# Shared experts, last routing and tile table of a mixture-of-experts layer put into one block after the attention; slot renumbering put into the routed experts

## What was changed

The attention's pipeline now ends after the step beyond its last batch. One new block holds what the six further steps did for the last two pairs, the tile table, the filling with zeros and the shared experts, interleaved by hand on each engine; the counts, the gate and the identity stay in SBUF. Loads of `zT_rows` and `x1` wait only on the stores that they need. The tile table holds one value per tile, its first row; the expert is that value divided by the region's size. The low parts of `h` are made by DVE in the first 14 of the 28 positions and by POOL after that. `move_slots` goes to DVE in 26 steps of the routed experts, on 112 partitions x 2048 elements where it was 128 x 1792; its load and store go to the routed stage, whose first 32 steps are written out.

```diff
-def attention_pipeline(eng, nb, step, last):
+def near(n, nb):
+
+    return lambda k: Batch(0, n + k) if 0 <= n + k < nb else None
+
+
+def attention_pipeline(eng, nb, step):
...
-    for n in range(nb - 4, nb + last):
+    for n in range(nb - 4, nb + 1):
...
-                attention_pipeline(sp, NB, step, TAIL)
-                sp.dma_start(counted, next_slot[0:1, :]).then_inc(counts_stored, 16)
-                for stored_, value in ((zT_stored, NB // 2), (slots_stored, NB), (counts_stored, 1)):
-                    sp.wait_ge(stored_, 16 * value)
-
-            @block.gpsimd
-            def _(pool):
+                return step
+
+            @block.sync
+            def _(sp):
+                attention_pipeline(sp, NB, sync_parts(sp))
...
+        wide.close()
+        with ExitStack() as st:
...
+                sp.wait_ge(zT_stored, 16 * (NB // 2 - 2))
+                load_w(0)
+                for b in range(NBLK - 1):
+                    load_zT(b)
+                load_w(1)
+                step((NB + 1) % 2, near(NB + 1, NB))
+                for p in range(2):
+                    sp.wait_ge(stored[p], 16 * (NB // 2 - 1))
+                for b in range(NBLK - 1):
+                    load_x(b)
+                for n in (NB + 2, NB + 3):
+                    step(n % 2, near(n, NB))
+                sp.wait_ge(zT_stored, 16 * (NB // 2))
+                load_zT(NBLK - 1)
+                for p in range(2):
+                    sp.wait_ge(stored[p], 16 * (NB // 2))
+                load_x(NBLK - 1)
+                load_w(2)
+                load_w(3)
+                for n in (NB + 4, NB + 5):
+                    step(n % 2, near(n, NB))
+                sp.wait_ge(places_ok, 1)
+                with nc.allow_non_contiguous_dma(reason="one number from each partition"):
+                    sp.dma_start(places.rearrange("j p -> p j"), place_i[:, :]).then_inc(places_out, 16)
+                sp.wait_ge(ends_ok, 1)
+                sp.wait_ge(zeros_ok, 1)
+                for e in range(NR):
+                    end = sp.value_load(ends[0:1, e:e + 1], min_val=0, max_val=NR * REGION - SLOTS)
+                    sp.dma_start(xs[bass.ds(end, SLOTS), :].rearrange("(s p) d -> p s d", p=128),
+                                 zeros[:, :].unsqueeze(1).broadcast_to([128, SLOTS // 128, D])).then_inc(filled, 16)
+                sp.wait_ge(places_out, 16)
+                sp.dma_start(tile_place[0:1, :], places.rearrange("(o j) p -> o (j p)", o=1)).then_inc(places_in, 16)
+                for j in range(NBLK):
+                    sp.wait_ge(added, (NE - 1) * NBLK + j + 1)
+                    sp.dma_start(out_v[:, B * j:B * (j + 1), :], X[:, B * j:B * (j + 1), :]).then_inc(x_stored, 16)
+                sp.wait_ge(places_in, 16)
+                sp.wait_ge(filled, 16 * NR)
+                sp.wait_ge(slots_stored, 16 * NB)
+                sp.wait_ge(x_stored, 16 * NBLK)
...
+                _, row_rstd, scatter = pool_parts(pool)
+                row_rstd(last_row)
+                for b in range(NB - 5, NB):
+                    scatter(Batch(0, b), 0, TOP)
+                for p in range(LATE, POS):
+                    split_h(nc.gpsimd, p)
+                    if p == LATE + 2:
+                        split_weights(nc.gpsimd, 3)
...
+                normed(last_row)
+                high_weights(0)
+                high_rows(0)
+                turned_rows(pairs[1])
+                odds_of(pairs[1])
+                high_rows(1)
+                for p in range(POS):
+                    n = p % 2
+                    act.wait_ge(gate_mm, p + 1)
+                    if p >= 2:
+                        act.wait_ge(h32_done, p - 1)
+                    nc.scalar.activation(gated[n][:, :], gate_ps[:, n, :], ACT.Silu).then_inc(gated_done, 1)
+                    act.wait_ge(h32_done, p + 1)
+                    if p >= 2:
+                        act.wait_ge(down_mm, p - 1)
+                    nc.scalar.activation(h[n][0][:, :], h32[n][:, :], ACT.Copy).then_inc(h_hi_done, 1)
+                    if p + 2 < NBLK:
+                        high_rows(p + 2)
+                    if p % NBLK == 2 and p < POS - NBLK:
+                        high_weights(p // NBLK + 1)
...
+                def count_tiles():
+                    second.after()
+                    chain.link(V.scalar_tensor_tensor(out=held[:, :], in0=next_slot[:, :], scalar=-1.0, in1=regions[:, :], op0=ADD, op1=SUB))
+                    V.tensor_scalar(ends[:, :], next_slot[0:1, :], -1.0, None, ADD).then_inc(ends_ok, 1)
+                    V.memset(zeros[:, :], 0.0).then_inc(zeros_ok, 1)
+                    chain.link(V.tensor_tensor(full[:, :, :], held[:, :].unsqueeze(2).broadcast_to([Q, NR, LEVELS]),
+                                               levels[:, :].unsqueeze(1).broadcast_to([Q, NR, LEVELS]), ALU.is_gt))
+                    chain.link(V.tensor_reduce(tiles[:, :], full[:, :, :], AX.X, ADD))
+                    V.memset(less[:, 0:1], 0.0)
+                    V.tensor_scalar(less[:, 1:NR], tiles[:, 0:NR - 1], -float(SLOTS), float(REGION), MUL, ADD)
...
+                row_stats(last_row)
+                choose(pairs[0], 0, first)
+                row_shift(last_row)
+                for r in (1, 2):
+                    choose(pairs[0], r, first)
+                split_weights(nc.vector, 0)
+                low_rows(0)
+                for r in (3, 4, 5):
+                    choose(pairs[0], r, first)
+                for r in (1, 2):
+                    place(pairs[0], r, first)
+                low_rows(1)
+                for p in range(POS):
+                    n = p % 2
+                    if p == 4:
+                        for r in (1, 2):
+                            place(pairs[1], r, second)
+                    dve.wait_ge(gated_done, p + 1)
+                    dve.wait_ge(up_mm, p + 1)
+                    if p >= 2:
+                        dve.wait_ge(h_done, p - 1)
+                    V.tensor_tensor(h32[n][:, :], gated[n][:, :], up_ps[:, n, :], MUL).then_inc(h32_done, 1)
+                    if p < LATE:
+                        split_h(nc.vector, p)
+                    if p:
+                        add(p - 1)
+                    if p + 2 < NBLK:
+                        low_rows(p + 2)
+                    if p % NBLK == 2 and p // NBLK < 2:
+                        split_weights(nc.vector, p // NBLK + 1)
+                    if p == 0:
+                        for r in (4, 6):
+                            place(pairs[0], r, first)
+                    if p == 1:
+                        for r in (0, 1, 2):
+                            choose(pairs[1], r, second)
+                    if p == 2:
+                        for r in (3, 4, 5):
+                            choose(pairs[1], r, second)
+                    if p == 4:
+                        for r in (4, 6):
+                            place(pairs[1], r, second)
+                    if p == 5:
+                        count_tiles()
+                    if p == 6:
+                        sums = sum_tiles()
+                    if p == 7:
+                        place_tiles(*sums)
+                add(POS - 1)
...
+                rows_turn(pairs[1], None, None)
+                logits(pairs[1], None)
+                ranks(pairs[0], None)
+                for p in range(POS):
+                    if p == 4:
+                        pe.wait_ge(added, 2)
+                        ranks(pairs[1], None)
+                    gate_up(p)
+                    if p:
+                        down(p - 1)
+                down(POS - 1)
+        tail.close()
+        routed_experts(nc, xs, ys, tile_place, packed, NT, ident, slots_made, slots, regions, less)
...
-            for off in range(-2, 6):
+            for off in range(-2, 30):
                 at(0, off)
-            with eng.Fori(0, (NT - 8) // 4) as i:
-                for off in range(6, 10):
+            with eng.Fori(0, (NT - 32) // 4) as i:
+                for off in range(30, 34):
...
-                first = sp.value_load(tile_place[0:1, 1, bass.ds(t.count(1), 1)], min_val=0, max_val=xs.shape[0] - SLOTS)
+                first = sp.value_load(tile_place[0:1, bass.ds(t.count(1), 1)], min_val=0, max_val=xs.shape[0] - SLOTS)
...
-                expert = sp.value_load(tile_place[0:1, 0, bass.ds(t.count(1), 1)], min_val=0, max_val=packed.shape[0] - 1)
+                expert = first // (xs.shape[0] // packed.shape[0])
...
+                if n == 1:
+                    with nc.allow_non_contiguous_dma(reason="eight numbers to a row"):
+                        sp.dma_start(slot[:, :, :], slots_made.rearrange("b q k -> q b k")).then_inc(slots_in, 16)
...
+            sp.wait_ge(moving, MOVES)
+            with nc.allow_non_contiguous_dma(reason="eight numbers to a row"):
+                sp.dma_start(slots.rearrange("b q k -> q b k"), slot[:, :, :]).then_inc(slots_kept, 16)
```

(182 more changed lines are left out.)

317 lines of the change are left out of this document (147 added, 170 removed).

## The computation

```python
x = x + tanh(g_xattn[0]) * perceiver_attention(ctx, layernorm(x), ...)
x = x + tanh(g_ffn[0]) * ffn(layernorm(x), ...)

def ffn(x, ...):
    shared = silu(xf @ sh_gate_w) * (xf @ sh_up_w) @ sh_down_w      # 256 -> 512 -> 256
    topk_idx, w = route(xf, router_w, e_bias)   # sigmoid scores, 4 of 8 groups, 8 of 64 experts
    tok = argsort(topk_idx.reshape(-1)) // 8    # rows grouped by expert
    o = silu(grouped(xf[tok], gate_w)) * grouped(xf[tok], up_w)     # 256 -> 128 per expert
    routed = zeros.at[tok].add(grouped(o, down_w) * w)
    return shared + routed
```

## Baseline

| | |
|---|---|
| measured time, median of 3 | 2949.85 us (2946.67 to 2951.0) |
| time of the profiled execution | 2959.23 us |
| its span | 2957.2 us |
| busy: PE, PEld | 84%, 75% |
| busy: DVE, ACT, POOL | 65%, 39%, 51% |
| mean granted clock of TensorE | 0.926 |

### Profiler output for the unedited kernel

One profiled execution on the slowest core, in us unless ns is written; L12 is line 12 of the kernel. 1 busy time (PEld: TensorE's weight loads), 2 busy tenths in 40 slices (PEclk: granted clock), 3 DMA queues, 4 the chain that ended last, 5 costly groups with the idle time before them and its releaser, 6 DMA issues. The chain is left out here.

```text
span 2957.2 us, 54408 instructions
## 1 busy us (share of the span) xinstructions
PE 2470.2 (84%) x15863; PEld 2208.8 (75%) x15863; DVE 1935.1 (65%) x5065; ACT 1166.6 (39%) x2504; POOL 1513.4 (51%) x1466
## 2 busy tenths in 40 slices
PE   4799999999999999941697888888867788849999
PEld 4699888888888888830586777777756677638887
DVE  3677888888888888752954444444446666555555
ACT  2344444444444444411134555555532222223332
POOL 0333455555555555452335777777767777413333
PEclk8899999999999999975898999999988877779999
DMA  2000111111111111135507898888864444320001
GB/s 80 26 16 29 43 55 55 54 54 54 54 54 54 54 54 52 42 91 175 196 31 228 264 266 264 267 267 266 268 195 121 136 126 127 89 68 17 11 11 50
DMA packets 251648, 322.70 MB, mean 109 GB/s; under 512 B 47774, under 2 KB 199673, under 8 KB 251546
## 3 DMA queue, kind: packets, MB, share of 16 engines
q1 hardware_dynamic: 216628, 254.48, 28.6%
q0 software_dynamic: 24576, 58.75, 6.8%
q10 hardware_dynamic: 10342, 8.21, 1.0%
HBM read 206.70 MB, written 114.64 MB: 109 GB/s over the span
## 5 line engine op out<-in xcount | busy, mean ns | idle before, releaser
L2081 POOL TENSOR_TENSOR r_w_lo<-r_w_raw,r_w_hi 128x768 fp32r<-128x768 f32 x176 | 324.2, 1842 | 173.3 <-ACT r_w_hi L2100 172.7
L582 ACT ACTIVATE probs<-score_ps,nmax 128x487 f32<-128x487 f32 x224 | 149.6, 668 | 533.6 <-DVE nmax L707 533.6
L1742 POOL DMA_INDIRECT c_got<-slots_out,c_slot x256 | 251.4, 982 | 76.6 <-issue 70.1
L1370 POOL TENSOR_TENSOR L_h_lo<-L_h,L_h_hi 128x512 fp32r<-128x512 f32 x98 | 135.4, 1382 | 301.1 <-ACT L_h_hi L1408 301.1
L524 POOL DMA_INDIRECT slots_in<-z_now,e_slot x256 | 245.9, 961 | 76.1 <-issue 70.4
L2118 DVE TENSOR_TENSOR r_xT_lo<-r_turn_ps,r_xT_hi 128x512 fp32r<-128x512 f32 x176 | 121.7, 691 | 188.5 <-ACT r_xT_hi L2095 188.5
L2100 ACT ACTIVATE r_w_hi<-r_w_raw 128x768 fp32r<-128x768 f32 x176 | 148.7, 845 | 174.2 <-DMA r_w_raw<-in_L_ffn_packed 174.0
L74 PE MATMUL fill_ps<-pT_hi,xn_hi 125*128 125x448 f32 (+1 forms) x512 | 191.3, 374 | 26.3 <-ACT e_odds L656 13.9
L74 PE MATMUL r_up_ps<-r_xT_hi,r_w_hi 128*128 128x256 f32 x704 | 200.6, 285 | 1.1 <-POOL r_w_lo L2081 1.1
L75 PE MATMUL r_up_ps<-r_xT_lo,r_w_hi 128*128 128x256 f32 x704 | 200.4, 285 | 0.0
L76 PE MATMUL r_up_ps<-r_xT_hi,r_w_lo 128*128 128x256 f32 x704 | 200.2, 284 | 0.0
(11 more groups left out here) (362 smaller groups left out, 8353.5 us busy)
## 6 DMA issues: line engine op xcount, KB each, us to landing
r_w_raw<-in_L_ffn_packed SPq DMA_DIRECT2D x176, 384.0 KB, 4.2
r_rows<-slots_in SPq DMA_DIRECT2D x176, 256.0 KB, 3.8
slots_out<-r_y SPq DMA_DIRECT2D x176, 256.0 KB, 4.3
slots_in<-g_zeros SPq DMA_DIRECT2D x64, 256.0 KB, 2.1
ctx_raw<-in_ctx SPq DMA_DIRECT2D x32, 375.0 KB
c_cT<-in_ctx_T SPq DMA_DIRECT2D x32, 368.0 KB
slots_in<-z_now,e_slot POOLq DMA_INDIRECT x256, 2.6
c_got<-slots_out,c_slot POOLq DMA_INDIRECT x256, 2.8
```

Of the source, the lines that this page charges most:

```text
L582: nc.scalar.activation(probs[n][:, :], score_ps[:, n, 0:KEYS], ACT.Exp, bias=nmax[:, n:n + 1], accum_out=rowsum[:, n:n + 1]).then_inc(exp_ ...
L1370: eng.tensor_tensor(h[n][1][:, :], h32[n][:, :], h[n][0][:, :].bitcast(F32), SUB).then_inc(h_done, 1)
L1742: nc.gpsimd.indirect_dma_start(out=got[p][k][:, :], out_offset=None, in_=ys, in_offset=bass.IndirectOffsetOnAxis(ap=slot_now[p][:, k:k + 1 ...
L2081: nc.gpsimd.tensor_tensor(lo[:, :], buf(w_raw, d)[:, :], hi[:, :].bitcast(F32), SUB).then_inc(w_done, 1)
```

## Forecast, written ahead of the run

The prediction took the kernel to wait more than compute where the change acts, with DVE the limit in the renumbering steps; 106 - 27 - 4 = 75 us gained gave 2875 us, between 2850 and 2905 us.

## Measured

The kernel now needs 5.3% less time.

The kernel takes 2795.09 us (median of 4, 2794.55 to 2796.86) where the kernel before takes 2950.43 us beside it (median of 4, 2946.67 to 2952.06): a ratio of 0.9472, with a 95% interval of 0.946 to 0.9483. The profiled execution took 2795.61 us, with a span of 2793.9 us.

A forecast was written before the change was run, and what follows sets the result against it.

The forecast's parts named there:

- The routing and the tile table beside the shared experts, 106 us gained: From the attention's end to the routed experts: first routed tile at 1470 us where it was about 1576, removing 106 us.
- The renumbering in 26 steps of the routed experts, 27 us back: In the routed experts: DVE becomes the limit in 26 steps, at about 4.5 us each, so 27 us come back.
- The late slot store, 4 us back: Slot store, moved to the routed stage: coming late, it adds some 4 us.
- A tile takes 200/58 = 3.45 us there: Pace in the routed experts: 3.45 us a tile, DVE busy for 1.79 us of it, so 1.66 us are spare.

## Review

### Why the prediction was right in its direction and wrong in its size

The main cause of the 155 us is twofold. TensorE's idle time between the attention and the shared experts is mostly gone, together with the renumbering beside the shared experts: the first routed result comes 102.1 us earlier (1481.1 instead of 1583.2 us), of which 95 to 97 us belong to the change; the rest was there in the first 320 us, where runs of the same code differ as much. And SyncE, which issues all transfers of the routed experts, has one register load less per tile: the expert computed by division and not loaded, alone in the kernel before, gives 95 us (2857.48 instead of 2952.73 us). Some 30 us are given back.

- **The routing and the tile table beside the shared experts, 106 us gained: right in total.** From the first matmul of the routed experts (1467.0 instead of 1569.4 us) it was 102.4 us, or 98 us without what was there in the first 320 us. The parts of the forecast were each off by some us, and the errors cancel. The shared experts start at 1312.6 us, where 1305 us was forecast, since TensorE waits for the last rows to be routed, 15.7 and 14.8 us. Their matmuls take 144.3 us where 148 us was forecast and 162.4 us was measured before. From the last of them to the first tile of the routed experts it is 10 us, where 17 us was forecast.
- **The renumbering in 26 steps of the routed experts, 27 us back: right in size, by luck.** DVE was busy for 93.00 us of 93 there, as forecast, and 23 tiles passed, 4.04 us each, where about 4.5 us was forecast. The stage took 528.6 us, and 502.0 us in the kernel with the division and without the renumbering: 26.6 us. But this is counted from a pace of 2.87 us a tile. Over the 24 steps that hold a long operation, the old pace of 3.40 us would have given about 24 x (4.04 - 3.40) = 15 us. A step that was shorter than forecast and a base that was shorter as well cancel.
- **The late slot store, 4 us back: right.** From the last routed result to the first gather there are 11.1 us instead of 7.4.
- **"A tile takes 200/58 = 3.45 us there": this step failed.** The pace of the routed experts was taken as given, with DVE's work alone counted against it, and the expert's number by division stood in the diff and was given no price. It was the largest missing term: with this line alone the stage went from 595.1 us to 502.0 us, so 93 us. Before, SyncE needed 1.39 us from the issue of a tile's rows to that of its weights, with the load between them, and the profile shows no wait of it for another engine from 1700 to 1900 us, while ScalarE waited 85 times from 1600 to 1900 us for the weights to arrive, for 81.5 us. After the change, the 1.39 us had become 0.61 us. A third load, its result unused, made the kernel before 81 us slower, 0.46 us a load, and a second load put back into the kernel after made that one 99 us slower. Writing out 24 more steps of the stage on the other engines, alone in the kernel before, changed nothing (2954.24 beside 2952.73 us).

The Trainium skill, Trainium Kernel Development and Optimization, section "Key Constraints", says that transfers issued from several engines share the same DMA engines, so that issuing from more than one only saves the sequencer's issue time. In the kernel before, SyncE's time for a tile's issues and register work set the pace: the DMA engines' mean share was 0.90 at 265 GB/s between 1800 and 1900 us, and 0.96 at 316 GB/s in the same stretch after it. Whether a second issuing engine would have done the same was not run.

By the sum: 102 + 93 - 27 - 4 - 2 (the rest of the kernel) = 162 us, against 163.3 us between the two spans; with 95 to 97 us as the first term it is 155 to 157 us, against the 155 us of the medians.

### What to carry to other kernels

A pace that looks like that of the compute engines or of the memory can be set by the queue that issues the transfers: if an engine waits for a load on nearly every tile, and the issuing queue shows no waits in a view of it, add up what that queue does per tile, register loads and address arithmetic included. Where that queue sets the pace, a value that can be worked out from one already in a register should not be loaded again. When work is moved onto a stage, count its price from the pace that the stage has after the whole change, and give every line of the diff that lies in a loop of 176 turns a price, small as it looks.

### What the runs showed of the hardware that was not expected

- The first load of a tile, one value from SBUF into a register of SyncE, takes 271 to 274 ns in the median (263 ns at the shortest, 1134 ns at the longest) in the kernels before and after; the second one of before has a median of 353 ns. A load added to the kernel before cost it 0.46 us, with the register work behind it (81.2 us for 176). The Trainium skill, DMA: Bandwidth & Descriptors, section "Latency and other measured facts", puts the floor of a `tensor_load` at about 600 ns; the shortest load here, 263 ns, and the first load's medians are less than half of that, and the measurement decides here.
- Two loads side by side cost differently in two kernels: with a second load put back into the kernel after, one of the two had a median of 660 ns; with a third load added to the kernel before, the load directly behind it had 265 ns. The rows don't say why.
- With one load less on SyncE, the stage moved 316 to 320 GB/s per 100 us, with the DMA engines busy for 0.96 to 0.97. The Trainium skill, DMA: Bandwidth & Descriptors, section "Specifications", gives about 358 GB/s as the limit of HBM for one core, half of a stack's 716 GB/s; this kernel runs on one core, and while no stretch of 25 us of this stage came above 327 GB/s, one of 5 us reached 386. PE was busy for 92 to 95 us of 100 at the same time, and SyncE waited for only 12.0 us of 200, so these runs don't separate which of the three limits the stage now.
